# Where two layers meet in a four-layer graph network: half-width rows for the last group of counts, turns of three blocks, late rows straight into the table, weights by SyncE, a ring of ten places at the end

## The chip, the core and the metric

The kernel runs on one core of a Trainium2 chip. The metric is the device time of one execution in microseconds, as a median of three executions; beside it stands one profiled execution, whose trace is read below. TensorE is called PE here, its weight load PEld, VectorE DVE, ScalarE ACT, GpSimd POOL and SyncE SP; a q behind a name (SPq, ACTq) means that the engine's instruction stream issues a DMA.

## The reference

The graph has N = 6250 nodes and E = 100,000 edges, drawn at random and sorted by their target. Four graph networks run one after the other, each followed by a residual sum and a layer norm. The change touches the first and the last:

```python
# L0: four layers of width H = 256
te = silu(t[:, None] @ time_w1 + time_b1) @ time_w2 + time_b2
h = x @ in_w + in_b + te
deg = segment_sum(ones, dst_with_loops)
dinv = 1.0 / sqrt(deg)
norm = (dinv[src] * dinv[dst])[:, None]
for i in range(4):
    xw = h @ gcn_w[i]
    agg = segment_sum(xw[src] * norm, dst, num_segments=N) + gcn_b[i]
    h = h + agg
    r = silu(ln(h @ res_w1[i] + res_b1[i], res_g1[i], res_be1[i]))
    r = ln(r @ res_w2[i] + res_b2[i], res_g2[i], res_be2[i])
    h = h + r
out0 = silu(h @ out_w1 + out_b1) @ out_w2 + out_b2
# L1: segment_sum((x @ W + b)[src] * edge_weight, dst)
# L2: segment_sum(relu(concat(x[src], x[dst]) @ W_edge + b_edge), dst), then an MLP
# L3: like one layer of L0 with width 128, then a parametric relu
```

## The kernel before

**Sums over edges as matrix products.** The sum over edges is a product of a 6250 x 6250 matrix of counts (how many edges lead from node a to node b, plus the loops) with the table of rows. The counts lie in HBM as `cmat`, float16: 13 groups (`NGD`) of 500 target columns (`GD`), each row padded to 512; the last group has 250 columns, in rows of 512 as well. Nodes go in `NB` = 50 blocks of `PB` = 125. The table for a layer is `Y`, in SBUF: for each block two pieces (hi and lo) of the rows of h times dinv.

**Before the layers (0 to some 900 us).** Edges are matched with others of the same target group and source block, so that each cell of `cmat` is written once; POOL writes the counts with 784 indirect DMAs (L460, tiles of 128). SP zeroes `cmat` first, then `wmat`, the matrix of edge weights that L1 will read (13 groups of 13,312 KB): nine groups (`WEARLY`) in one go (L335), and the other four in 104 pieces of 512 KB between the ring loads of the layers (L392, every second chunk from chunk `WZ` = 30). Behind L335 in SP's queue stand the address table (L339) and the 50 stores of the first rows h0 (L345), which come out of a stage of PE, ACT and DVE with three buffers (L1229 writes h). The layers start when those stores have landed. Because POOL is still scattering then, SP waits in layer 0 before each group g until the tiles that group needs are placed (L378).

**The layers.** `layer0()` runs 4 layers of 13 windows W; window W = 13 l + g sums the columns of group g in layer l. A window has 25 chunks of 2 blocks: a ring load of 256 KB (SP, L386, four places), a widening cast to float32r (ACT, L670, `ringf`) and 8 matmuls (PE, L928), 200 a window. Window g works meanwhile on the four blocks of rows that window g-1 summed: each block is five items on PE (`p1`, `t1`, `uu`, `vv`, `t2`), one after every ten matmuls, with ACT evacuations and on DVE the function `slot()` between them (hs L1267, ts L1277, two layer norms, y_lo L1317). The finished rows are stored by ACT to `table_h` and, scaled, to `table_y` (L651, L653), through a ring `yst` of three. SP loads `table_y` into `Y` for the next layer (L371, `y_load`, four blocks a time) as soon as the last window of a layer has used those blocks.

**Where two layers meet.** Windows g = 12 of a layer and g = 0 of the next are called a meeting here: W12 and W13, W25 and W26, W38 and W39. Window 12 runs blocks 44 to 47, window 0 blocks 48 and 49. Every block must have come through `table_y` before window 0 reaches it: y_load 11 (blocks 44 to 47) stands at chunk 19, y_load 12 (48 and 49) at chunk 23. Window 0 also loads and multiplies `auxr` (L400, L677, L953), an auxiliary matrix of counts that `correct` folds into each window. Behind the last block's stores ACT issues the next layer's eleven weight loads (L514, L517, L520), which wait for h of that block.

**Weights of edges.** From window `WS` = 15 DVE weighs: per "quad" q (196 of them) four passes of L1361 over a slice `alike_r` and a row `w_row`, whose results POOL scatters into `wmat` (L499, four indirect DMAs a quad) before it loads the slices of quad q+2 (L476 and L478, two buffers each). `weigh_some` does one quad after an even block and two after an odd one, so six in a window of four blocks, in the meetings as well.

**The end.** After window 51 two blocks are left over with no window beside them, then `rest()` computes L1, L2 and L3. Its last stage goes over the 13 groups of `cmat` once more (PE L2124), from 65 ring loads of ten blocks (`CD` = 10, 1,280 KB, two places, L1641), widened by ACT (L1872, two of three) and POOL (L1712, one of three).

## Time and profile before

| | us |
|---|---|
| median of three executions (lowest, highest) | 6546.93 (6545.19, 6551.9) |
| the profiled execution | 6545.36 |
| its span in the trace | 6543.6 |
| PE busy | 5555.9 (85%) |
| DVE busy | 3039.8 (46%) |
| ACT busy | 2706.4 (41%) |
| POOL busy | 2800.0 (43%) |
| DMA traffic | 1329.62 MB, 203 GB/s on the mean |

Shares of the whole span average over stages with different limits: preparation, four layers, the three other networks. A stage is to be read by itself. "Idle before" names the last thing that the engine waited for. The granted clock of PE (PEclk) is given as a share of full speed, the DMA share as the mean busy share of the core's 16 DMA engines.

### The profile page before, as it was taken

The numbers are of one execution on the slowest core, as the hardware profiler recorded it, in microseconds if no ns is written. First come the engines' busy times: TensorE is split into PE (matmuls) and PEld (weight loads), VectorE is DVE, ScalarE is ACT, GpSimd is POOL, SyncE is SP. The second block draws the span as 40 slices with busy tenths as digits, with TensorE's granted clock in tenths as the row PEclk, the third lists the DMA queues.
The fourth block names the chain that finished last, engine by engine and source line by source line (L and its number), as shares of the span: only waits on it lengthen the run. The fifth ranks groups of instructions, "written<-read, shape, count | busy, mean of one in ns | idle before, by whom it ended". The sixth has DMA issues, their size and how long they took to land. (4 is left out here: it accounts for less than half of the span.)

```text
span 6543.6 us, 97048 instructions
## 1 busy us (share of the span) xinstructions
PE 5555.9 (85%) x27353; PEld 4317.3 (66%) x27354; DVE 3039.8 (46%) x11062; ACT 2706.4 (41%) x5299; POOL 2800.0 (43%) x3095
## 2 busy tenths in 40 slices
PE   1888279987889998899988999969998777777698
PEld 1336258876678887788876888744446666666576
DVE  6997224443336665366663665450003333333444
ACT  1892045544445554455544555420003222222565
POOL 2015576666205554255552554000002777777232
PEclk9996579998999999999999999979999999999899
DMA  8989947864757778676787666358995211121266
GB/s 342 418 317 384 369 123 249 259 213 123 196 162 218 216 216 239 194 217 217 219 236 196 198 201 190 117 116 287 311 309 189 53 52 53 52 53 52 86 249 237
DMA packets 590094, 1329.62 MB, mean 203 GB/s; under 512 B 117504, under 2 KB 236235, under 8 KB 556115
## 3 DMA queue, kind: packets, MB, share of 16 engines
q1 hardware_dynamic: 417277, 985.03, 46.0%
q0 software_dynamic: 110464, 192.06, 10.8%
q10 hardware_dynamic: 61958, 147.85, 6.4%
q8 instruction: 176, 2.88, 0.2%
q14 instruction: 219, 1.79, 0.1%
HBM read 902.31 MB, written 423.51 MB: 203 GB/s over the span
## 5 line engine op out<-in xcount | busy, mean ns | idle before, releaser
L928 PE MATMUL PSL<-ringf,Y 125*128 125x500 f32 (+1 forms) x10400 | 2620.1, 396 | 154.2 <-ACT ringf L670 154.2
L928 PEld LDWEIGHTS PSL<-ringf,Y 125*128 125x128 f32 x10400 | 1891.7, 191 | 472.4 <-ACT ringf L670 89.6
L670 ACT CAST ringf<-ring 125x1000 fp32r<-125x1000 f16 (+1 forms) x1300 | 1239.9, 993 | 455.1 <-DMA ring<-cmat 357.8
L499 POOL DMA_INDIRECT wmat<-w_val,w_at x784 | 790.8, 1009 | 1329.4 <-DVE alike_r L1361 1086.7
L460 POOL DMA_INDIRECT cmat<-cnt,idx x784 | 772.2, 985 | 533.7 <-DMA cmat<-cnt,idx 312.5
L1681 POOL DMA_INDIRECT G_late<-table_d,idx_ring_late x832 | 788.0, 947 | 258.0 <-issue 227.6
L1956 PE MATMUL PS<-HR_late,slots_late 125*128 x1664 | 386.0, 314 | 238.0 <-DMA G_late<-table_d,idx_ring_late 227.4
L2203 DVE TENSOR_TENSOR HR_late<-PS,HR_late 125x128 f32 x832 | 242.3, 291 | 674.5 <-PE PS L1966 469.7
L1277 DVE TENSOR_TENSOR ts<-PSL,r_b 125x256 f32<-125x256 f32 x200 | 85.0, 425 | 909.8 <-PE PSL L864 909.8
L1956 PEld LDWEIGHTS PS<-HR_late,slots_late 125*128 125x128 f32 x1664 | 251.3, 190 | 347.7 <-issue 343.4
L509 ACT ACTIVATE zs<-ts,nmr,R 125x256 f32<-125x256 f32 x200 | 120.2, 601 | 704.2 <-DVE nmr L1324 704.2
L1718 ACT ACTIVATE slots_late<-PS 128x512 f32<-128x512 f32 x208 | 124.3, 597 | 654.6 <-PE PS L1958 654.6
L509 ACT ACTIVATE junk_a<-PSL,one 128x128 bf16<-128x128 f32 (+2 forms) x784 | 339.9, 477 | 126.0 <-PE PSL L777 118.1
L1361 DVE SCALAR_TENSOR_TENSOR alike_r<-alike_r,w_row 128x256 bf16<-128x256 bf16 (+2 forms) x784 | 360.5, 520 | 17.9 <-DMA w_row<-w_pad 10.4
L2124 PE MATMUL PS<-ringf_late,Y_late 125*128 125x500 f32 (+1 forms) x1300 | 307.3, 389 | 65.7 <-ACT ringf_late L1872 52.2
L1127 DVE SCALAR_TENSOR_TENSOR junk_d<-PSL,mask 128x256 bf16<-128x256 f32 (+2 forms) x784 | 350.8, 520 | 26.1 <-DMA alike<-junk_d 16.1
L772 PE MATMUL PSL<-code_v,code_u 128*128 128x256 bf16 (+2 forms) x784 | 264.0, 348 | 75.0 <-DVE junk_d L1127 54.1
L1958 PE MATMUL PS<-G_late,ident 128*128 128x128 f32 x1664 | 324.6, 276 | 0.0
L2124 PEld LDWEIGHTS PS<-ringf_late,Y_late 125*128 125x128 f32 x1300 | 234.9, 192 | 122.2 <-issue 49.7
L2069 PE MATMUL PS<-A_late,HR_late 125*128 125x500 f32 (+1 forms) x652 | 272.8, 572 | 3.3 <-DMA A_late<-wmat 2.7
L2069 PE MATMUL PS<-HR_late 125*128 125x500 f32 (+1 forms) x648 | 268.2, 567 | 1.6 <-DMA HR_late<-wmat 1.6
L2289 DVE TENSOR_TENSOR A_late<-PS,A_late 125x512 f32<-125x512 f32 (+1 forms) x13 | 8.7, 671 | 542.1 <-PE PS L2055 542.1
(390 smaller groups left out, 8166.9 us busy)
## 6 DMA issues: line engine op xcount, KB each, us to landing
ring<-cmat SPq DMA_DIRECT2D x1300, 256.0 KB
wmat<-z SPq DMA_DIRECT2D x9, 13312.0 KB
A_late<-wmat SPq DMA_DIRECT2D x85, 1024.0 KB, 4.9
HR_late<-wmat SPq DMA_DIRECT2D x84, 1024.0 KB, 4.8
cmat<-z SPq DMA_DIRECT2D x13, 6400.0 KB, 63.9
ring_late<-cmat SPq DMA_DIRECT2D x65, 1280.0 KB
alike<-junk_d ACTq DMA_DIRECT2D x28, 2464.0 KB, 13.4
alike_r<-alike POOLq DMA_DIRECT2D x196, 352.0 KB
```

Source lines behind the costliest of these rows:

```text
L460: pool.indirect_dma_start(celem, bass.IndirectOffsetOnAxis(ap=idx[:, t:t + 1], axis=0), cnt[:, t:t + 1], None).then_inc(scattered[t % 4], 16)
L499: pool.indirect_dma_start(welem, bass.IndirectOffsetOnAxis(ap=w_at[:, q // 4 % 3, q % 4 * 4 + s:q % 4 * 4 + s + 1], axis=0), w_val[:, q % ...
L509: return nc.scalar.activation(out_, in_, f, **k)
L670: nc.scalar.copy(ringf[0:PB, q % RINGF, :, 0:width(W)], ring[0:PB, q % RING, :, 0:width(W)])\
L928: ins = nc.tensor.matmul(PS[:, 2 * (W % 2) + half, 0:width(W)], Y[0:PB, st, piece, half * 128:half * 128 + 128], ringf[0:PB, q % RINGF, st ...
L1127: v.scalar_tensor_tensor(junk_d[:, r % 2, t % RT // 4, at:at + n], PS[:, t % 4, 0:n], 0.0, mask[:, 0:n], ALU.is_equal, ALU.mult, accum_out ...
L1361: v.scalar_tensor_tensor(part, part, 1.0, (w_row0, w_row1)[k][:, s * 128:s * 128 + n], ALU.mult, ALU.mult, accum_out=w_val[:, q % 4, s:s + ...
L1681: pool.indirect_dma_start(G[:, k * d:(k + 1) * d], None, table, bass.IndirectOffsetOnAxis(ap=idx_ring[:, k:k + 1], axis=0))\
L1956: nc.tensor.matmul(PS[:, 6 + g % 2, j * D:(j + 1) * D], OHT[0:PB, g % 2, j, :], HR[0:PB, bass.ds(block_at(pe, word, j, D), D)], start=True ...
L1958: ins = nc.tensor.matmul(PS[:, 6 + g % 2, j * D:(j + 1) * D], ident[:, :], G[:, k * D:(k + 1) * D], start=False, stop=True)
L2069: ins = nc.tensor.matmul(PS[:, W % 2, 0:width(W)], node(HR, i, D), w_ring[c % RINGW][0:PB, k, 0:width(W)], start=(i == 0), stop=False)
L2124: ins = nc.tensor.matmul(PS[:, W % 2, 0:width(W)], Y3[0:PB, st, piece, :], ringf[0:PB, u % RINGL, st % CH, 0:width(W)], start=(st == 0 and ...
```

## The change

1. **Half-width rows.** `stride(W)` gives rows of 256 for the last group; its counts are read, scattered and given their diagonal by that stride, in the layers and at the end. A ring load of the last group is then 128 KB. Two more DVE operations compute the scatter's addresses.
2. **Turns of three blocks.** `turns(W)` lays down after which matmul which item stands. Window 12 takes three blocks (44, 45, 46), an item every 12 matmuls; window 0 takes three (47, 48, 49). After window 51 three blocks are left over.
3. **Late rows straight into the table.** Blocks from `KEPT` = 46 on are written by ACT and DVE into `Y` itself, when the last window has used that block; they have neither store to nor load from `table_y`. The last y_load takes two blocks and stands at chunk 16. PE waits for the writes of those blocks.
4. **Weights by SP.** The eleven loads leave ACT; SP issues four behind chunk 24 of window 0 (after a wait for h of the last block), four behind chunk 0 of window 1 and three behind its chunk 1. `gate_bias` in window 1 waits for all.
5. **Zeroing of `wmat`.** Five groups in one go in place of nine; 208 pieces of 512 KB (in place of 104) at the odd chunks of windows 1 to 11 and 14 to 20.
6. **Weighing.** From window 21 on in place of 15, two quads after every block, none in windows 12 and 0.
7. **The ring at the end.** Loads of two blocks (256 KB, and 128 KB for the last group) in ten places, in place of ten blocks in two places.

```diff
-CD = 10
+CD = 2
+RINGD = 10
@@
-WZ = 30
-WS = 15
-WEARLY = 9
+WS = 21
+WEARLY = 5
+KEPT = 46
+PACED = [(W, n) for W in range(1, 21) if W % 13 not in (0, 12) for n in range(1, 25, 2)]
@@
+def stride(W):
+    return 512 if W % NGD < NGD - 1 else 256
+def counts_of(cmat, W):
+    g = W % NGD
+    return bass.AP(cmat.tensor, g * 6400 * 512, [[NB * stride(g), 128], [1, NB * stride(g)]])
@@
+    def turns(W):
+        g = W % NGD
+        if g == 0:
+            return {10 * j + 9: (W, j) for j in range(16)} if W else {}
+        step, n = (12, 16) if g == NGD - 1 else (10, 20)
+        at = {step * j + 9: (W, j - 1) for j in range(1, n)}
+        if g > 1:
+            at[9] = (W - 1, 19)
+        return at
@@ sync, the loop over chunks
-                sp.dma_start(ring[:, q % RING, :, :],
-                             cmat[g * 6400:(g + 1) * 6400, :].rearrange("(p i) c -> p i c", i=NB)
-                             [:, CH * n:CH * n + CH, :]).then_inc(ring_ld[q % RING], 16)
-                if q >= WZ and (q - WZ) % 2 == 0 and (q - WZ) // 2 < (NGD - WEARLY) * NBW // 2:
-                    G, i = divmod((q - WZ) // 2, NBW // 2)
+                sp.dma_start(ring[:, q % RING, 0:CH * stride(W)], counts_of(cmat, W)[:, CH * n * stride(W):CH * (n + 1) * stride(W)])\
+                    .then_inc(ring_ld[q % RING], 16)
+                if (W, n) in PACED and PACED.index((W, n)) < (NGD - WEARLY) * NBW // 2:
+                    G, i = divmod(PACED.index((W, n)), NBW // 2)
@@
-                    if n == 19:
+                    if n == 16:
                         y_load(l, 11)
-                    if n == 23:
-                        y_load(l, 12)
+                    if n == NCHUNK - 1:
+                        sp.wait_ge(S.h2, NB * l)
+                        weights_in(l, 0)
+                if g == 1 and l > 0 and n < 2:
+                    weights_in(l, 4 + 4 * n)
@@ scalar
-            if g == 0 and t == 10:
+            if g == 0 and t == 15:
                 flush(l - 1)
-                if l < L:
-                    act.wait_ge(S.h2, NB * l)
-                    layer_weights(l)
                 return
@@
+            if b >= KEPT:
+                act.wait_ge(S.mdone, NCHUNK * (NGD * (B // NB + 1) - 1) + b // CH + 1)
+                act_fn(Y[0:PB, b, 0, :], hg[0:PB, W % 3, b % 4, :], ACT.Copy, scale=dinv[0:PB, b:b + 1]).then_inc(S.hi, 1)
+                return
@@ tensor
+                    elif st >= KEPT:
+                        pe.wait_ge(S.hi, NB * (l - 1) + st + 1)
+                        pe.wait_ge(S.lo, NB * (l - 1) + st + 1)
@@ vector
-        def weigh_some(W, b):
-            if W >= WS:
-                for _ in range(1 + b % 2):
+        def weigh_some(W):
+            if W >= WS and W % NGD not in (0, NGD - 1):
+                for _ in range(2):
@@ rest(), the last stage
-                if cc >= 2:
-                    widened(sp, CD // CH * (cc - 1) - 1)
-                    sp.wait_ge(ring_ld[cc % 2], 16 * (cc // 2))
+                if cc >= RINGD:
+                    widened(sp, CD // CH * (cc - RINGD + 1) - 1)
+                    sp.wait_ge(ring_ld[cc % RINGD], 16 * (cc // RINGD))
```

How the instructions move is seen at three places. On ACT, at the end of the last block in window 0 (layer 1 to layer 2; `yst` and `table_y` are the way through HBM, `w_a` to `c_gb` the weights), there stands before:

```order
L670 CAST ringf<-ring 125x2x500
L677 CAST auxf<-auxr 125x392
L651 DMA table_h<-hg 125x256
L653 DMA table_y<-yst 125x512
L514 DMA w_a<-in_L_gnn_res_w 128x2x256
L514 DMA w_b<-in_L_gnn_res_w 128x2x256
L514 DMA w_c<-in_L_gnn_gcn_w 128x2x256
L517 DMA r_b<-in_L_gnn_res_b 128x256 x2
L517 DMA r_g<-in_L_gnn_res_g 128x256
L517 DMA r_be<-in_L_gnn_res_be 128x256
L517 DMA r_gb<-in_L_gnn_gcn_b 128x256
L520 DMA c_g<-in_L_gnn_res_g 128x2x1
```

and in the changed kernel, whose lines have other numbers:

```order
L736 CAST auxf<-auxr 125x392
L572 ACTIVATE rT<-PSL,c_be,c_g 128x125 x2
L729 CAST ringf<-ring 125x2x500
L736 CAST auxf<-auxr 125x392
L710 DMA table_h<-hg 125x256
L572 ACTIVATE Y<-hg,dinv 125x256 x2
L710 DMA table_h<-hg 125x256 x2
L729 CAST ringf<-ring 125x2x500
```

The weight loads have left ACT, and the last rows go to `Y` where they went to `yst` and `table_y`.

On SP, at the step from window 0 to window 1 of that layer, before (`hg` is the load of h rows for the blocks of window 1):

```order
L386 DMA ring<-cmat 128x1024
L400 DMA auxr<-cmat 128x512
L371 DMA Y<-table_y 112x2x512
L371 DMA Y<-table_y 13x2x512
L386 DMA ring<-cmat 128x1024
L400 DMA auxr<-cmat 128x512
L386 DMA ring<-cmat 128x1024 x6
L358 DMA hg<-table_h 125x4x256
```

and changed, for layer 1, where zeroing still goes on (`wmat<-nought`):

```order
L447 DMA ring<-cmat 128x1024
L460 DMA auxr<-cmat 128x512
L419 DMA w_a<-in_L_gnn_res_w 128x2x256
L419 DMA w_b<-in_L_gnn_res_w 128x2x256
L419 DMA w_c<-in_L_gnn_gcn_w 128x2x256
L419 DMA r_b<-in_L_gnn_res_b 128x256
L447 DMA ring<-cmat 128x1024
L419 DMA r_b<-in_L_gnn_res_b 128x256
L419 DMA r_g<-in_L_gnn_res_g 128x256
L419 DMA r_be<-in_L_gnn_res_be 128x256
L419 DMA r_gb<-in_L_gnn_gcn_b 128x256
L447 DMA ring<-cmat 128x1024
```

The weights stand between the last ring load of window 0 and the first two of window 1.

On DVE, at the end of two successive blocks of an ordinary window with weighing, before (one group of `L1361` rows of 512, 384 and twice 256 columns is one quad):

```order
L1317 SCALAR_TENSOR_TENSOR yst<-hg,dinv,yst 125x256
L1361 SCALAR_TENSOR_TENSOR alike_r,w_val<-alike_r,w_row 128x512
L1361 SCALAR_TENSOR_TENSOR alike_r,w_val<-alike_r,w_row 128x384
L1361 SCALAR_TENSOR_TENSOR alike_r,w_val<-alike_r,w_row 128x256 x2
L1267 SCALAR_TENSOR_TENSOR hs<-PSL,dinv,hg 125x256
```

and changed:

```order
L1368 SCALAR_TENSOR_TENSOR yst<-hg,dinv,yst 125x256
L1412 SCALAR_TENSOR_TENSOR alike_r,w_val<-alike_r,w_row 128x512
L1412 SCALAR_TENSOR_TENSOR alike_r,w_val<-alike_r,w_row 128x384
L1412 SCALAR_TENSOR_TENSOR alike_r,w_val<-alike_r,w_row 128x256 x2
L1412 SCALAR_TENSOR_TENSOR alike_r,w_val<-alike_r,w_row 128x512
L1412 SCALAR_TENSOR_TENSOR alike_r,w_val<-alike_r,w_row 128x384
L1412 SCALAR_TENSOR_TENSOR alike_r,w_val<-alike_r,w_row 128x256 x2
L1317 SCALAR_TENSOR_TENSOR hs<-PSL,dinv,hg 125x256
```

Before, this single quad alternates with a pair; now the pair stands behind every block.

## Rows read from the trace of the kernel before

**Rows 1.** Stretches: us, busy PE PEld DVE ACT POOL, PEclk, DMA share, GB/s.

```profile
1278.00:1337.00 59.00, 59.00 (x274) 49.46 (x273) 27.52 (x102) 33.27 (x47) 33.62 (x34) 1.00 0.80 259
1711.00:1767.00 56.00, 44.53 (x289) 39.77 (x288) 27.61 (x105) 25.07 (x50) 0.00 (x0) 0.94 0.96 245
1767.00:1876.00 109.00, 82.00 (x430) 68.68 (x429) 20.27 (x75) 41.27 (x65) 0.00 (x0) 0.91 0.79 198
2525.00:2595.00 70.00, 50.08 (x295) 44.24 (x294) 39.03 (x154) 26.12 (x52) 32.27 (x38) 0.85 0.99 264
2595.00:2712.00 117.00, 84.98 (x429) 70.99 (x427) 29.11 (x115) 41.80 (x65) 26.38 (x31) 0.88 0.81 213
4196.00:4241.00 45.00, 37.78 (x267) 35.14 (x265) 25.25 (x99) 20.10 (x42) 0.00 (x0) 0.97 0.40 123
4241.00:4272.00 31.00, 15.64 (x36) 9.35 (x36) 16.76 (x68) 4.42 (x11) 0.00 (x0) 0.61 0.04 13
```

**Rows 2.** What SP issues ahead of the layers: start us, us, instruction, count.

```profile
438.18 335.94 SPq L335 DMA_DIRECT2D wmat<-z  x9
810.75 85.13 SPq L345 DMA_DIRECT2D table_h<-h  x50
```

**Rows 3.** Waits of DVE, 700 to 900 us: total, times, longest.

```profile
DVE h L1229 <- issue: 121.3, 30, 109.8
```

**Rows 4.** POOL's scatters of counts by stretch: us, busy (count), clock, DMA share, GB/s.

```profile
441.00:671.00 230.00, 120.22 (x117) 0.67 1.01 386
671.00:815.00 144.00, 80.29 (x83) 0.51 0.98 371
983.00:1386.00 403.00, 245.31 (x251) 1.00 0.79 254
1554.00:1643.00 89.00, 62.39 (x64) 0.85 0.34 98
```

**Rows 5.** Waits of ACT for the ring, windows 8 to 10 of layer 0.

```profile
ACT ringf L670 <- DMA ring<-cmat: 58.2, 6, 26.5
```

**Rows 6.** Waits of PE in the second meeting, 2525 to 2712 us.

```profile
PE PSL L928 <- ACT ringf L670: 25.9, 8, 13.4
PE PSL L883 <- ACT zs L509: 13.6, 6, 7.4
PE PSL L864 <- ACT hT L616: 9.8, 3, 5.3
```

**Rows 7.** Timeline of ACT behind the last block of that meeting: start us, us.

```profile
2672.37 0.90 ACTq L514 DMA_DIRECT2D w_a<-in_L_gnn_res_w  x1
...
2681.09 0.91 ACTq L520 DMA_DIRECT2D c_gb<-in_L_gnn_gcn_b  x1
```

**Rows 8.** Timeline of PE at the same place.

```profile
2683.17 2.04 PE L928 MATMUL PSL<-ringf,Y 125*128 125x500 f32 x4 [13.41 <-ACT ringf L670]
```

**Rows 9.** Timeline of DVE, one pair of quads and the next block.

```profile
2978.88 0.69 DVE L1361 SCALAR_TENSOR_TENSOR alike_r<-alike_r,w_row 128x512 bf16<-128x512 bf16 x1
...
2982.46 0.47 DVE L1267 SCALAR_TENSOR_TENSOR hs<-PSL,dinv,hg 125x256 f32<-125x256 f32 x1
...
2986.95 0.42 DVE L1277 TENSOR_TENSOR ts<-PSL,r_b 125x256 f32<-125x256 f32 x1 [3.56 <-PE PSL L864]
...
2993.26 0.69 DVE L1361 SCALAR_TENSOR_TENSOR alike_r<-alike_r,w_row 128x512 bf16<-128x512 bf16 x1
```

**Rows 10.** Timeline of POOL over the same pair.

```profile
2991.73 0.97 POOL L499 DMA_INDIRECT wmat<-w_val,w_at  x1 [1.91 <-DMA wmat<-w_val,w_at]
...
2993.27 0.57 POOL L478 DMA_DIRECT2D w_row<-w_pad  x1
```

**Rows 11.** DMA issues, 2890 to 3303 us: count, KB each, us to landing.

```profile
w_at<-w_addr POOLq DMA_DIRECT2D x10, 8.0 KB, 6.0
```

**Rows 12.** A stretch of the last stage (columns as in rows 1).

```profile
6243.00:6270.00 27.00, 25.41 (x115) 20.25 (x115) 10.12 (x32) 15.82 (x17) 8.93 (x9) 1.00 0.68 254
```

**Rows 13.** Waits of PE in the last stage, 6165 to 6543 us.

```profile
PE PS L2124 <- ACT ringf_late L1872: 18.4, 21, 2.2
```

More of the change, by code:

```diff
@@ L226, in layer0 @@
     prep.close()
-    ring = keep("ring", [128, RING, CH, 512], f16)
+    ring = keep("ring", [128, RING, CH * 512], f16)
     ringf = keep("ringf", [128, RINGF, CH, 512], f32r)
@@ L272, in layer0, with layer_weights, block_of, blocks_in @@
     block = ctx.enter_context(nc.Block())
+    def layer_weights(l):
+        return ([(dst[:, :, :], v.rearrange("(k p) n -> p k n", p=128))
+                 for dst, v in ((w_a, a.L0_gnn_res_w1[l, :, :]), (w_b, a.L0_gnn_res_w2[l, :, :]),
+                                (w_c, a.L0_gnn_gcn_w[l, :, :]))] +
+                [(dst[:, :], v.rearrange("(a n) -> a n", a=1).broadcast_to([128, H]))
+                 for dst, v in ((r_b1, a.L0_gnn_res_b1[l, :]), (r_b2, a.L0_gnn_res_b2[l, :]),
+                                (r_g2, a.L0_gnn_res_g2[l, :]), (r_be2, a.L0_gnn_res_be2[l, :]),
+                                (r_gb, a.L0_gnn_gcn_b[l, :]))] +
+                [(dst[:, :], v.rearrange("(c p) -> p c", p=128))
+                 for dst, v in ((c_g1, a.L0_gnn_res_g1[l, :]), (c_be1, a.L0_gnn_res_be1[l, :]),
+                                (c_gb, a.L0_gnn_gcn_b[l, :]))])
+    def turns(W):
[7 more added lines that the diff above has]
+        return at
+    def block_of(W, t):
+        l, g = divmod(W, NGD)
+        return (NB * l - 3 if g == 0 else NB * l + 4 * (g - 1)) + t // 5
+    def blocks_in(l, g):
+        if g == 0:
+            return range(NB * l - 3, NB * l)
+        return range(NB * l + 4 * (g - 1), NB * l + 4 * g - (g == NGD - 1))
+    def y_place(B):
+        return KEPT * (B // NB) + B % NB
     @block.sync
@@ L691, in item @@
                 act.wait_ge(S.weights_loaded, 16 * 11 * (l + 1))
-            first = NB * l - 2 if g == 0 else NB * l + 4 * (g - 1)
-            B, what = first + t // 5, t % 5
+            B, what = block_of(W, t), t % 5
             if what == 1:
@@ L708, in after_chunk @@
                 agg_out(W - 1)
-            if n == 1 and W:
-                item(W - 1, 19)
-            for t in range(19):
-                if (10 * t + 19) // (4 * CH) == n:
-                    item(W, t)
+            for at, (V, t) in turns(W).items():
+                if at // (4 * CH) == n:
+                    item(V, t)
         for q in range(NCHUNK * (WINDOWS + 1) + AHEAD):
@@ L889, in item @@
             l, g = divmod(W, NGD)
-            if W == 0 or (g == 0 and t >= 11) or (g == 0 and t == 10):
-                if W and g == 0 and t == 10:
-                    vv(NB * l - 1, False)
+            if g == 0 and t == 15:
+                vv(NB * l - 1, False)
                 return
-            first = NB * l - 2 if g == 0 else NB * l + 4 * (g - 1)
-            B, what = first + t // 5, t % 5
+            B, what = block_of(W, t), t % 5
             if what == 0:
@@ L933, in _ @@
                             ins.then_inc(S.mdone, 1)
-                        if (4 * st + 2 * piece + half) % 10 == 9:
-                            if W:
-                                if turn == 0:
-                                    item(W - 1, 19)
-                                else:
-                                    item(W, turn - 1)
-                                if turn == 0 and g == 1 and l:
-                                    gate_bias(l)
-                            turn += 1
+                        at = 4 * st + 2 * piece + half
+                        if at in given:
+                            item(*given[at])
+                        if at == 9 and g == 1 and l:
+                            gate_bias(l)
                 if g == 0:
@@ L960, in _ @@
                     correct(W - 1)
-        item(WINDOWS - 1, 19)
         correct(WINDOWS - 1)
-        for t in range(11):
-            item(WINDOWS, t)
+        for V, t in turns(WINDOWS).values():
+            item(V, t)
     @block.vector
@@ L1381, in _ @@
             if g == 0 and l > 0:
-                for b in range(4 * (NGD - 1), NB):
-                    slot(NB * (l - 1) + b)
-                    weigh_some(W, b)
+                for B in blocks_in(l, g):
+                    slot(B)
+                    weigh_some(W)
                 flush(l - 1)
@@ L1388, in _ @@
                     gate_bias(l)
-                for b in range(4 * (g - 1), 4 * g):
-                    slot(NB * l + b)
-                    weigh_some(W, b)
+                for B in blocks_in(l, g):
+                    slot(B)
+                    weigh_some(W)
             if g == 0 and l < L:
@@ L2410, in gnn @@
                  some([f"h_back{j}" for j in range(NH)], two), table_h, spill, *consts, cmat, wmat,
-                 some(["ring_ld0_late", "ring_ld1_late"], two), some(["aux_ld0_late", "aux_ld1_late"], two),
+                 some([f"ring_ld{j}_late" for j in range(RINGD)], two), some(["aux_ld0_late", "aux_ld1_late"], two),
                  some(["out_st0", "out_st1"], two), out, two)
```

72 lines of the change are left out of this document (34 added, 38 removed).

## The prediction

> **What bounds the kernel now.** I cut the span into the stretches that the change touches, since the shares of the whole mix stages with different limits. The first view is the table of stretches [rows 1]. An ordinary window of the layers takes 59.0 us and PE is busy for all of it at full clock, although the DMA share is already 0.80 (that window has zeroing beside it): its price can fall only by fewer matmuls. Where two layers meet it is otherwise. Windows 12 and 0 take 56 + 109 = 165 us the first time, with PE busy for 126.5, and 70 + 117 = 187 the second, with PE busy for 135 (the clock is down to 0.85, so the same matmuls also take longer). The third meeting repeats the second, within 1 us. In window 12 the DMA share is 0.96 and 0.99: these windows wait for transfers. The last window of layer 3 shows what window 12 is without table loads and weighing: 45 us at a share of 0.40, PE 37.8.
>
> The second view is SP's timeline and the waits ahead of the layers. Zeroing nine groups holds SP's queue for 336 us, up to 774; the stores of h0 stand behind it [rows 2], and the stage that makes h0 stops once for 109.8 us [rows 3]. The layers then start at 901, behind the last of those stores.
>
> The third view counts POOL's scatters by stretch [rows 4]. They are the other bound of layer 0. Targets are sorted, so group g needs about 784 x 500 (g+1) / 6250 = 62.7 (g+1) tiles. Windows 8 to 10 wait for them: ACT waits 58.2 us for ring loads, 26.5 at the longest [rows 5].
>
> **The change part by part.** Sums are made against the profiled 6545.4 us (span 6543.6 and 1.8 around it); the median shown is 1.6 above that.
>
> *Zeroing and the start of the layers.* Five pieces of 336 / 9 = 37.3 us end at about 625 rather than 774 in SP's queue. The stall of 109.8 goes, bar the end of the address table's move, and the layers could start some 100 us sooner. But then POOL is late. Scatters ran at 117 / 230 = 0.51 a us beside both zeroings, 83 / 144 = 0.57 beside the tail of the second, 251 / 403 = 0.62 beside ordinary windows, 64 / 89 = 0.72 where little else moved [rows 4]. From 671 to 801 (130 us) POOL now gets the last rate in place of the second: 0.15 x 130 = 20 tiles more, and that is all it gains. Up to group 11 (752 tiles) the path is set by the 784 scatters, not by the start. 20 tiles at 0.72 are 27 us. Against this go some 17 zero pieces that now fall beside windows 9 to 11 and slow the scatter there: I take 7 us. **Front: -20**; ends -44 (zeroing costs the scatter nothing) and -5 (windows 9 to 11 scatter at 0.62 throughout). Windows 14 to 20 get zeroing that they had not; windows with it ran at 59.0 [rows 1], so PE hides it. Should it show, at 1 us in each of seven windows it is +7.
>
> *Meetings.* (a) Weighing leaves windows 12 and 0. The first meeting has none and is 165.6 long, the others 186.5 [rows 1]: -21 each in meetings 2 and 3. (b) Window 12 goes from 56.7 to about 41: half the ring bytes (25 x 128 KB less), and three blocks rather than four. The window in layer 3 that has no table loads takes 44.3 with four blocks [rows 1]; a block's items are about 2.8 of PE, so 41.5. -15. (c) In window 0 the eleven weight issues are a hole of 9.7 us in ACT [rows 7], and PE stands for 13.4 [rows 8]. They leave; the final evacuation before them leaves PE about 3 of it: -10. (d) The third block in window 0 adds its items, +2.9. (e) `table_y` carries 4 blocks less each way, each 250 KB, 2 MB at some 213 GB/s is 9 us of transfer, of which PE waits for ring data a part: -3. (f) SP now waits for h of the last block ahead of 9.7 us of weight issues, and the first ring loads of window 1 are queued behind; four places of ring are 9 us of cover, and PE's `gate_bias` waits for all eleven: +6, ends 0 (cover suffices) and +13 (the whole hole of rows 8 comes back on SP). Sum of (b) to (f): -19. **Meetings: -19 - 40 - 40 = -99.** The ends are -60 (window 12 stays at 0.9 DMA share and gains only half of (b), with (f) at its end) and -125 (the waits of PE for zs and hT [rows 6], 23 us in meeting 2, go with the lower load too).
>
> On (c) the Trainium skill ("DMA: Bandwidth & Descriptors", section "Issuing engines are not separate DMA queues") speaks against expecting more than issue time from another engine: all issuers share the core's DMA rings' engines. Row and rule would give the same move of 9.7 us of issue, which (f) already charges to SP.
>
> *Weighing, two quads after every block.* This is the part that can cost. Weights have the same work as before, 196 quads, but in 98 blocks rather than 131. The slices have two buffers, so quad q+2 is loaded only when POOL has scattered quad q. From the first pass of a pair to the issue of the second load after it are 2993.27 - 2978.88 = 14.4 us [rows 9, 10], of which 1.9 are a wait for a landing; a small load of that queue lands 6.0 after its issue [rows 11]. So the slices for the second quad of the next pair are there 12.5 + 6.0 = 18.5 us after the pair began. Before, a single quad lay between pairs, and two blocks (29.5 us) were there for that trip. Now the period P of pairs has to satisfy 2P = 18.5 + 1.8 + S: the trip, the last quad's own passes (half of the 3.6 from 2978.88 to 2982.46), and the block's chain on DVE up to its next weighing, S = 2993.26 - 2982.46 = 10.8 [rows 9]. P = 15.55, against 59.0 / 4 = 14.75 for PE: +0.8 a block. Some 8 of the 98 (first pairs of a row of windows) go free: 90 x 0.8 = **+72**. The lower end is 0 to +20: S holds a wait of 3.56 for PE [rows 9], and where DVE is late, this can shrink by more than the 1.6 that is missing in 2P. The upper end: with the 1.9 counted in, 2P = 33.0, P = 16.5, +1.75 x 90 = +158. I take the middle value since it comes straight from the rows.
>
> *The end.* A window of the last stage takes 27.0 with PE busy 25.4 [rows 12], and the greatest wait is for ACT's casts, 18.4 us in all [rows 13]: these stand when a load of ten blocks is not there. Smaller pieces in as many bytes of buffer come earlier and free their places sooner. 1.6 x 12 = 19, of which I leave 5 for the group's evacuation; the first piece of 256 KB is there some 2 us before one of 1,280, and the last group moves half the bytes: -4. **End: -18**, ends -25 and -10.
>
> Here the Trainium skill ("DMA: Bandwidth & Descriptors", section "Bandwidth") speaks against the change: it asks for DMAs of 1 MiB or more to come within 75% of peak. The trace's 256 KB loads ran, among other traffic, at 259 GB/s in an ordinary window [rows 1], as fast as the last stage's 254 with 1,280 KB [rows 12]; by the row nothing is lost, by the rule the ring would fall short of what it has.
>
> *After window 51* three blocks are left over rather than two. The stretch of 31 us with PE busy half holds two blocks [rows 1]: one more costs about 11.2, and window 51 gives back 2.8 for its items and 3.7 for its lighter ring: **+5**.
>
> Costed at nothing: two DVE operations of address arithmetic (hidden by scatters at 0.5 a us; uncovered, below 2 us); waits of PE for rows written into `Y` (blocks 46 to 49 are read last in window 0, behind the last evacuation; uncovered, one evacuation, 3 us a meeting).
>
> Sum: -20 - 99 - 18 + 72 + 5 = -60, so 6485.4 on the profiled execution, and 6487 as a median.
>
> **The rivals.** A change within 0.2% (13 us) can't be told from none.
>
> *A. The pairs throttle the windows more.* Each wait of DVE for slices delays hs, then PE's items, and PE has no slack at all. For: the trip of 18.5 exceeds P, the rows' other end gives +158; landings vary. Against: DVE waits for PE 3.56 a block. With P = 16.5 the sum is -60 + 86 = +26: 6573. It passes into slower at P = 16.3, that is when the trip is over 20 us. This one ends on the other side.
>
> *B. The pairs cost nothing.* The slack of DVE swallows all: -60 - 72 = -132, 6415. For: DVE waits for PE in every block. Against: the trip, which the slack doesn't shorten.
>
> *C. The front gives all of its 100 us.* That needs POOL to scatter at 0.72 from 801 on, in place of 0.62; then -80 more: 6407. Against: windows 8 to 10 already wait for it, with POOL never idle long.
>
> *D. Window 12 and 0 stay bound.* The clock of 0.85 and the waits for zs and hT [rows 1, 6] are of the blocks' chains, not of bytes, and a three-block window 0 has more of them. Then the meetings give only (a) and half of (b), -60: 6526.
>
> *E. The ring of small pieces is slower.* At 213 GB/s, what a meeting's 256 KB loads had [rows 1], 6.55 MB a window need 30.8 us rather than 27.0: +46 in place of -18, 6551. This is what the page's rule of 1 MiB would bring. Against: the row with 259.
>
> **How the numbers follow.** My forecast 0.48, A 0.14, B 0.17, C 0.04, D 0.13, E 0.04. The predicted time is the forecast's. For faster by over 0.2%: the forecast, B, C and D nearly whole, less a little for two bad cases together: 0.80. Slower by over 0.2%: most of A, 0.11. Within: 0.09. The range leaves out the far half of A and C: 6408 to 6552. The forecast's own range is 6455 to 6525.
>
> **What would show it.** Front: the stall of h gone from the waits, the first ring load near 800, but window 11 starting only 20 us sooner, and longer waits of ACT for the ring from window 7 on. Meetings: about 146 us each, no wait of 13 us on PE in window 0, window 12 near 41, its DMA share below 0.9, a short wait in window 1 at `gate_bias`. Weighing: windows 21 to 24, 27 to 37 and 40 to 50 at some 62 us in place of 59, DVE waiting for `w_row` once a block and PE for hs or hT behind it. End: the waits for `ringf_late` nearly gone, windows near 25.8. Wrong would be the prediction above all if windows with weighing take 59.0 (B) or over 65 (A), or if SP's weight issues open a gap in window 1 as wide as the one they close.

## The result and the profile after

The changed kernel takes 6562.18 us (median of 20 executions, 6545.22 to 6580.15) against 6546.41 (20 executions, 6536.65 to 6559.65): the ratio is 1.0020, 95% interval 1.0012 to 1.0029. It is slower by 16 us, about 0.2%, where 6487 and a gain of 60 was forecast. The profiled execution after is the longest of the twenty, 6580.15 (span 6578.3), so the traces differ by 35 us and the medians by 16.

Where the 35 us are is read from the ends of the windows (ACT's first copy of a window's sum, `aggT`). All sums of windows below are worked out this way. The first row of the table is contained in the second.

| part | before | after | difference | forecast |
|---|---|---|---|---|
| first ring load | 901.2 | 790.5 | -110.7 | -100 |
| end of window 11's sum | 1710.6 | 1676.2 | -34.4 | -20 |
| three meetings | 165.6, 186.5, 186.6 | 158.2, 160.2, 161.0 | -59.3 | -99 |
| windows 21-24, 27-37, 40-50 | 1533.0 | 1697.5 | +164.5 | +72 |
| window 51 | 44.3 | 37.1 | -7.2 | -6.5 |
| on to the first group's end in the last stage | 1977.4 | 1976.2 | -1.2 | +11 and a first load of -2 |
| the other twelve groups | 314.7 | 285.7 | -29.0 | -16 |

The rest (+1) is in windows 14 to 20 and behind the last group. Every part but the stretch behind window 51 went the way that was forecast. The one part that costs was mis-sized by more than the whole forecast gain.

Each row comes from one execution, and two rows are at their high end here. The four runs below that keep this weighing in the changed kernel have 1688.5 to 1695.1 for the same 26 windows, and four that do the same work in the meetings have 468.9 to 470.9 for the three meetings, where this trace has 1697.5 and 479.4. The first meeting of the kernel before, 165.6 here, is 163.2 and 170.9 in two runs that change nothing up to there. So a difference of some 10 us in such a sum, or of some 5 in one meeting, is not settled by a pair of traces.

**Stretches of the changed kernel** (columns as in [rows 1]): window 12 and window 0 twice, window 51, two windows with weighing, two groups of the last stage.

```profile
1676.00:1725.00 49.00, 40.94 (x276) 37.54 (x275) 22.17 (x82) 24.60 (x48) 0.00 (x0) 0.97 0.89 222
1725.00:1834.00 109.00, 88.33 (x445) 74.19 (x445) 26.10 (x98) 42.69 (x68) 0.00 (x0) 0.89 0.72 187
2520.00:2573.00 53.00, 42.33 (x273) 38.51 (x272) 25.66 (x97) 23.92 (x47) 11.43 (x13) 0.94 0.98 246
2573.00:2680.00 107.00, 84.80 (x446) 71.20 (x444) 26.16 (x99) 43.10 (x69) 0.00 (x0) 0.93 0.72 183
...
4268.00:4305.00 37.00, 33.90 (x252) 31.80 (x250) 19.03 (x75) 18.62 (x39) 0.00 (x0) 1.00 0.27 78
...
2382.00:2452.00 70.00, 62.13 (x274) 51.36 (x273) 41.83 (x166) 33.53 (x48) 41.44 (x49) 0.95 0.68 203
3698.00:3759.00 61.00, 59.18 (x272) 48.88 (x271) 39.59 (x161) 31.57 (x43) 42.66 (x50) 1.00 0.73 210
6281.00:6306.00 25.00, 24.31 (x113) 20.25 (x113) 11.57 (x32) 17.05 (x18) 9.77 (x10) 1.00 0.95 331
6306.00:6330.00 24.00, 24.00 (x113) 20.05 (x112) 11.51 (x32) 16.02 (x17) 8.50 (x9) 1.00 0.84 276
```

The reader sees three things. The windows with weighing take 61 to 70 us at a DMA share of only 0.7, DVE busy for 40 to 42 and POOL for 41 to 43 of 61 to 70. PE has its 59 us of work as before and stands for the rest; no other engine and no transfer is full, which points to a chain. Window 12 has become shorter, but its DMA share is still 0.89 and 0.98. The last stage has PE busy throughout.

**The chain in the weighing windows** shows in the waits from 2743 to 3408 us (engine, line, what was waited for: total, times, longest):

```profile
PE PSL L906 <- DVE hs L1317: 54.6, 25, 6.5
```

```profile
DVE alike_r L1412 <- DMA w_row<-w_pad: 71.3, 34, 6.8
```

```profile
POOL wmat L562 <- DVE alike_r L1412: 133.1, 69, 8.7
POOL wmat L562 <- issue: 70.6, 210, 1.9
POOL wmat L562 <- DMA wmat<-w_val,w_at: 32.4, 41, 2.6
```

DVE stands for slices (165.5 us in the whole kernel, 10.4 before), hs comes late, PE stands for it. A single instance, DVE's timeline, and behind it POOL's for the loads in between:

```profile
2924.36 0.68 DVE L1412 SCALAR_TENSOR_TENSOR alike_r<-alike_r,w_row 128x512 bf16<-128x512 bf16 x1
...
2948.39 0.69 DVE L1412 SCALAR_TENSOR_TENSOR alike_r<-alike_r,w_row 128x512 bf16<-128x512 bf16 x1 [6.82 <-DMA w_row<-w_pad]
...
2963.05 0.69 DVE L1412 SCALAR_TENSOR_TENSOR alike_r<-alike_r,w_row 128x512 bf16<-128x512 bf16 x1
```

```profile
2938.10 0.97 POOL L562 DMA_INDIRECT wmat<-w_val,w_at  x1 [2.60 <-DMA wmat<-w_val,w_at]
2939.08 0.58 POOL L539 DMA_DIRECT2D alike_r<-alike  x1
2939.64 0.58 POOL L541 DMA_DIRECT2D w_row<-w_pad  x1
```

A pair began at 2924.36; POOL reached the second load for the next pair at 2939.64, held up for 2.6 us by the landing of an earlier scatter; DVE could weigh it at 2948.39, 8.8 us after the load's issue. The trip is 24.0 us where 18.5 was taken, and the next pair begins 14.7 us behind the late quad.

**Ahead of the layers**, SP's timeline, the answer to [rows 2], and ACT's waits for the ring in windows 6 to 10, the answer to [rows 5]:

```profile
449.41 180.49 SPq L392 DMA_DIRECT2D wmat<-z  x5
694.70 0.35 SPq L396 DMA_DIRECT2D w_addr<-wt  x1
715.32 70.98 SPq L402 DMA_DIRECT2D table_h<-h  x50
```

```profile
ACT ringf L729 <- DMA ring<-cmat: 172.7, 15, 37.7
```

The stall of 109.8 in front of h is gone. What it freed is paid out as waits further on: 172.7 us where 58.2 stood, since POOL has placed the last groups only some 30 us sooner. Windows 6 to 10 take 86 to 95 us.

### The profile page after: what moved, and what is told of

Its sections match the earlier page's. It is cut to its first block and busy times, and to the rows that moved or that the text cites. A ratio compares the mean times of both kernels' runs of the same rounds, so it can differ in the third digit from the quotient of the medians.

```text
span 6578.3 us, 97619 instructions
## 1 busy us (share of the span) xinstructions
PE 5577.2 (85%) x27325; PEld 4325.0 (66%) x27354; DVE 3055.0 (46%) x11064; ACT 2709.2 (41%) x5299; POOL 2809.6 (43%) x3095
## 5 line engine op out<-in xcount | busy, mean ns | idle before, releaser
L980 PE MATMUL PSL<-ringf,Y 125*128 125x500 f32 (+1 forms) x10400 | 2652.3, 400 | 205.6 <-ACT ringf L729 205.0
L980 PEld LDWEIGHTS PSL<-ringf,Y 125*128 125x128 f32 x10400 | 1912.9, 193 | 531.1 <-issue 149.0
L1412 DVE SCALAR_TENSOR_TENSOR alike_r<-alike_r,w_row 128x256 bf16<-128x256 bf16 (+2 forms) x784 | 363.4, 522 | 171.0 <-DMA w_row<-w_pad 165.5
L823 PE MATMUL PSL<-code_v,code_u 128*128 128x256 bf16 (+2 forms) x756 | 251.6, 343 | 58.2 <-DVE junk_d L1177 52.7
L670 ACT COPY hT<-PSL 128x250 f32<-128x250 f32 x200 | 73.5, 368 | 466.1 <-PE PSL L906 466.1
```

The lines of the kernel that those rows point to most:

```text
L980: ins = nc.tensor.matmul(PS[:, 2 * (W % 2) + half, 0:width(W)], Y[0:PB, st, piece, half * 128:half * 128 + 128], ringf[0:PB, q % RINGF, st ...
L1412: v.scalar_tensor_tensor(part, part, 1.0, (w_row0, w_row1)[k][:, s * 128:s * 128 + n], ALU.mult, ALU.mult, accum_out=w_val[:, q % 4, s:s + ...
```

## The experiments

Each was timed in five rounds beside the kernel before, on the same chip. Three chips were used, so kernels are compared by their ratios to the kernel before and not by their microseconds. Ratios have 95% intervals; the changed kernel stands at 1.0020. A window's or a meeting's time comes from one trace each. In the first run the slices are loaded ahead of the scatters:

```diff
+            if q + 2 < NQ:
+                group_in(q + 2)
             for s in range(4):
                 pool.wait_ge(S.w_sums, 4 * q + s + 1)
...
-            if q + 2 < NQ:
-                group_in(q + 2)
```

> The changed kernel with one move on POOL: the slices of quad q+2 are loaded as soon as DVE has weighed quad q, ahead of the four scatters of q in place of behind them. Theory 1 (the trip through POOL sets the period of the pairs): the trip from the first pass of a pair to the issue of the next pair's second load falls from 13.5 to about 8.5 us, so 2P = 8.5 + 6 + 1.8 + 10.8 = 27 and P = 13.6, below PE's 14.75: windows with weighing go back to 59 to 60 us from a mean of 65.3, DVE's waits for w_row (165 us) vanish, and the kernel gains 140 to 160, to about 6405. Theory 2 (the engines themselves are too full with two quads a block: 3.6 us of DVE ahead of hs in each block, 53% to 60% of POOL): the waits for w_row go but PE goes on waiting for hs; windows stay at 63 or more and the gain is below 60.

Measured: 6420.48 us, ratio 0.981 (0.9795 to 0.9825), some 137 below the changed kernel. The same 26 windows take 1558.9 in place of 1697.5. Waits from 2695 to 3301 us, of DVE and of PE:

```profile
DVE alike_r L1412 <- DMA w_row<-w_pad: 28.2, 20, 3.4
```

```profile
PE PSL L906 <- DVE hs L1317: 12.6, 13, 2.2
```

```profile
2355.00:2415.00 60.00, 59.66 (x275) 49.51 (x274) 41.78 (x167) 33.56 (x48) 42.40 (x51) 1.00 0.75 237
```

The last row is a window with eight quads: DVE and POOL do as much work as before this move, and it takes 60.0. So the engines were not too full; the order of POOL's queue made the trip. DVE's waits for slices fall from 71.3 to 28.2 us in ten windows and do not vanish, as had been expected, and 26 us over the 26 windows stay.

**The pairs alone.** In the kernel before:

```diff
-WS = 15
+WS = 21
@@
-            if W >= WS:
-                for _ in range(1 + b % 2):
+            if W >= WS and W % NGD not in (0, NGD - 1):
+                for _ in range(2):
```

> The kernel before with only the weighing changed: from window 21, two quads after each block, none in windows 12 and 0. If each part's price stands by itself: +164 in 26 windows, less some 21 us in each of the meetings of layers 1 to 2 and 2 to 3: about +120, 6665. If the pairs are dear only beside the rest of the change (more zeroing, the weights on SP), it is below +60.

Measured: 6666.8 us, ratio 1.0176 (1.0163 to 1.0189), +115. The windows take 1695.5, as in the changed kernel within 2 us, and the second and third meeting, 174.1 and 172.5, give 12 and 14 back rather than 21 each. The first reading holds: the price is the pairs' own.

**Single and double blocks in turn.** In the changed kernel, with weighing from window 14 and nine groups zeroed in one go:

```diff
-WS = 21
-WEARLY = 5
+WS = 14
+WEARLY = 9
@@
-                for _ in range(2):
+                for _ in range(1 + b % 2):
```

> The changed kernel with one quad after an even block and two after an odd one, from window 14 on, still none in windows 12 and 0; so that zeroing ends in time, nine groups are zeroed in one go as before. Theory 1 (only pairs in successive blocks are dear): windows with weighing take 59.0 as before, -164 for them, and +32 for the nine groups (the price that this part had alone): about 6430. Theory 2 (part of the 164 is of the windows' new load): above 6470.

Measured: 6443.91 us, ratio 0.9848 (0.9834 to 0.9861). One of its windows:

```profile
2331.00:2390.00 59.00, 59.00 (x274) 49.47 (x273) 37.89 (x151) 33.27 (x47) 32.11 (x38) 1.00 0.71 216
```

59.0 again, and 1533.5 for the 26 windows, with DVE's waits for slices down to 2.7 us in ten of them. Together with the first run this settles the cause: more time for the trip removes the price wholly, a shorter trip removes all but 26 us of it.

**Nine groups in one go** in the changed kernel (`WEARLY = 9`, one number):

> The changed kernel with nine groups zeroed in one go as before, and the other four in 104 pieces in windows 1 to 9. Theory 1 (the scatters set the pace of layer 0): the layers start 110 us later but windows 6 to 10 wait less, so the end of window 11 is only about 34 later: +34, 6596. Theory 2 (the pieces that now stand in windows 10 to 20 cost as much as the early start gives): within 10 of the changed kernel.

Measured: 6594.21 us, ratio 1.0067 (1.0051 to 1.0082), +31 on the changed kernel by the ratios. The ring starts at 904.5 and window 11 ends at 1708.4, 32 later than in the changed kernel. The front is worth about 32, not 110.

**Zero pieces away from the scatters.** On the kernel of the first run:

```diff
-PACED = [(W, n) for W in range(1, 21) if W % 13 not in (0, 12) for n in range(1, 25, 2)]
+PACED = ([(W, n) for W in range(1, 5) for n in range(1, 25, 2)] +
+         [(W, n) for W in (11, 14, 15, 16, 17, 18, 19, 20) for n in range(1, 25) if n % 6])
```

> The kernel with the slices loaded first (6420), and of its 208 zero pieces only 48 in windows 1 to 4; the other 160 go to windows 11 and 14 to 20, twenty in each. Theory 1 (zero pieces slow the scatters that layer 0 waits for): between windows 5 and 10 the scatters run at 0.72 a us or more in place of 0.65, the end of window 11 comes 30 to 60 us sooner, and windows 14 to 20 stay at 59: about 6375. Theory 2 (the scatter runs at POOL's own pace): window 11 ends where it did, and if twenty pieces a window are too much for the transfers, the kernel is slower than 6420.

Measured: 6431.78 us, ratio 0.9833 (0.9819 to 0.9847), against 0.981 without the move. POOL's scatters beside windows 6 to 10 (us, busy (count), clock, DMA share, GB/s), first in the kernel of the first run, then here; and one of its windows with twenty pieces:

```profile
1166.00:1607.00 441.00, 297.41 (x305) 0.85 0.53 170
```

```profile
1168.00:1594.00 426.00, 302.24 (x310) 0.86 0.37 106
2052.00:2114.00 62.00, 59.63 (x276) 49.44 (x275) 27.25 (x104) 33.91 (x49) 0.00 (x0) 1.00 0.91 307
```

305 / 441 = 0.69 scatters a us became 310 / 426 = 0.73, and window 11 ends 9 us sooner, although zeroing has left these windows altogether. POOL's waits in that stretch of this run show why it is no more:

```profile
POOL cmat L524 <- issue: 82.9, 272, 0.3
POOL cmat L524 <- DMA cmat<-cnt,idx: 41.1, 38, 2.5
```

Only 41.1 of the 426 us are waits for an earlier scatter to land; the rest is POOL's scatters themselves and the gaps in which it issues them. Against the gain windows 14 to 20 take 425.0 in place of 415.4. Both theories hold in part, and nothing is gained.

**The ring at the end alone**, in the kernel before (`CD = 2`, `RINGD = 10` and the indices that follow from it):

> The kernel before with only the ring of the last stage changed: loads of two blocks in ten places. Theory 1 (pieces come when they are wanted): windows of 25 us in place of 27, and 25 to 29 us off the kernel, to about 6520. Theory 2 (the gain seen in the last stage is that of the half-width rows and of a different start): below 10.

Measured: 6504.36 us, ratio 0.9936 (0.9922 to 0.9949), about -42. Twelve groups take 288.8 in place of 314.7, and the trace has 13 us less up to the end of the first group. The first matmul of this stage, in the kernel before and here:

```profile
6160.22 2.00 PE L2124 MATMUL PS<-ringf_late,Y_late 125*128 125x500 f32 x4 [33.89 <-ACT ringf_late L1872]
6151.99 2.00 PE L2125 MATMUL PS<-ringf_late,Y_late 125*128 125x500 f32 x4 [33.95 <-ACT ringf_late L1873]
```

PE stands for the same 33.9 us before it, so the smaller first load brings the start no nearer. From this matmul to the group's end it is 57.7 us before and 50.1 here: these 8 are the ring's, and the other 5 lie ahead of the stage, where the pairs' run, with the old ring, has 4 of them too. The gain is more than the first theory's 25 to 29, and the half-width rows add 3 us to it (285.7).

**Weights back on ACT**, in the changed kernel:

```diff
-                    if n == NCHUNK - 1:
-                        sp.wait_ge(S.h2, NB * l)
-                        weights_in(l, 0)
-                if g == 1 and l > 0 and n < 2:
-                    weights_in(l, 4 + 4 * n)
@@
                 flush(l - 1)
+                if l < L:
+                    act.wait_ge(S.h2, NB * l)
+                    for dst, v in layer_weights(l):
+                        act.dma_start(dst, v).then_inc(S.weights_loaded, 16)
```

> The changed kernel with the eleven weight loads back on ACT, behind the last evacuations of window 0; SP waits for nothing there. Theory 1 (the issue time on ACT was a hole for PE, on SP it is covered by the ring): PE stands some 12 us again at each of the three meetings, window 0 grows by 8 to 10 and window 1 gives back at most 2: +18 to +30 against the changed kernel (which stands at 1.002 of before), about 6585. Theory 2 (window 0 is bound by the transfers of the table, and a hole late in it is caught up): within 6.

Measured: 6569.28 us, ratio 1.0039 (1.0026 to 1.0052). The intervals of the two kernels overlap a little; the ratios put this run 12 us above the changed kernel, below what the first theory asks and above the second's. PE's timeline, of this run and of the changed kernel at the same place of meeting 1:

```profile
1817.71 2.03 PE L979 MATMUL PSL<-ringf,Y 125*128 125x500 f32 x4 [7.91 <-ACT ringf L724]
```

```profile
1818.05 1.61 PE L980 MATMUL PSL<-ringf,Y 125*128 125x500 f32 x4 [2.40 <-ACT ringf L729]
...
1828.99 2.06 PE L980 MATMUL PSL<-ringf,Y 125*128 125x500 f32 x8 [0.85 <-ACT ringf L729]
```

The hole is there, 7.9 us in place of 2.4, but the three meetings take 158.7, 162.2 and 160.9: with 481.8 only 2 us more than the changed kernel's 479.4, and 11 to 13 more than the 469 to 471 of the other traces. So this part is worth between 2 and some 13 us in all three meetings; neither theory is confirmed.

**Without the table's bytes**, in the changed kernel. Each load moves two partitions in place of 125; the kernel leaves out nearly all of the table's transfers, so that most of the table of later layers stays as it was:

```diff
-            for p, m in ((0, 112), (112, PB - 112)):
+            for p, m in ((0, 1), (112, 1)):
```

> The changed kernel in which each load of table_y moves two rows of the partitions in place of 125, so that most of the table of layers 1 to 3 is left as it was: it leaves out the transfers of 31 MB, with all else in place. Theory 1 (windows 12 and 0 are bound by bytes, 1 MB of table beside each second or fourth chunk): window 12 falls from 49 to 54 to about 41 and window 0 from 107 to about 93, together 20 to 25 us a meeting and 60 to 75 in all. Theory 2 (the chains of the three blocks and the flush set these windows): below 20 in all.

Measured: 6488.91 us, ratio 0.9911 (0.9896 to 0.9926), some 71 below the changed kernel. Windows 12 and 0 of meeting 1, and window 12 of meeting 2 with one of PE's waits in it:

```profile
1671.00:1713.00 42.00, 38.32 (x275) 35.39 (x274) 21.80 (x81) 23.97 (x48) 0.00 (x0) 1.00 0.45 132
1713.00:1800.00 87.00, 82.44 (x448) 70.28 (x446) 26.61 (x100) 43.39 (x68) 0.00 (x0) 0.96 0.56 171
2484.00:2532.00 48.00, 40.33 (x273) 36.91 (x273) 25.76 (x97) 24.48 (x48) 11.21 (x13) 0.96 0.57 166
```

```profile
PE PSL L906 <- DVE hs L1317: 4.5, 1, 4.5
```

42 and 87 in place of 49 and 109; the meetings sum to 399.2, 80 less (70 against the traces with 469). All items of the three blocks, the flush and the weights are in it. So loading the table holds the two windows: it takes 23 of the 30 us of this meeting in window 0, where seven loads of 1 MB stand at chunks 0 to 12. Window 12 of the second and third meeting still takes 48: its first block waits 4.5 us for hs, behind the last quads of the window before.

**Full rows for the last group**, in the changed kernel (`stride` returns 512 always; the two DVE operations left out):

> The changed kernel with rows of 512 for the last group as before, all else as changed. Theory 1 (window 12 is bound by bytes): 25 x 128 KB = 3.2 MB more at some 240 GB/s is 13 us in each of three meetings, 6 in window 51 and 6 in the last group at the end: +50, 6610. Theory 2 (the ring's share is hidden and the table alone sets window 12): below +20.

Measured: 6578.16 us, ratio 1.0054 (1.004 to 1.0068), +22 by the ratios. The meetings take 501.5, +22 on the changed kernel's trace and +31 on the other traces, and window 12 is 58 and 63:

```profile
1673.00:1731.00 58.00, 44.16 (x277) 40.04 (x275) 22.24 (x82) 24.79 (x47) 0.00 (x0) 0.90 0.96 236
2516.00:2579.00 63.00, 46.70 (x272) 41.88 (x271) 25.49 (x96) 24.53 (x47) 10.83 (x14) 0.87 1.00 258
```

9 us a window 12 rather than the first theory's 13, so the ring's bytes are not hidden there; over the whole kernel +22 is nearer the second theory. Window 51 is unchanged at 37.1, so what it gained came from its fourth block's leaving and not from its ring.

**The table's loads further apart**, on the kernel of the first run:

```diff
-                if g == NGD - 1 and l < L - 1 and n in (9, 13, 17, 21):
-                    y_load(l + 1, (n - 9) // 4)
+                if g == NGD - 1 and l < L - 1 and n in (13, 17, 21):
+                    y_load(l + 1, (n - 13) // 4)
@@
-                    if n % 2 == 0 and n <= 12:
-                        y_load(l, 4 + n // 2)
-                    if n == 16:
-                        y_load(l, 11)
+                    if n in (0, 2, 4, 7, 9, 11, 13, 15, 18):
+                        y_load(l, 3 + (0, 2, 4, 7, 9, 11, 13, 15, 18).index(n))
```

> The kernel with the slices loaded first (6420), in which the loads of table_y are laid further apart: three in window 12 (chunks 13, 17, 21) in place of four, nine in window 0 at chunks 0, 2, 4, 7, 9, 11, 13, 15, 18 in place of eight at 0 to 12 and 16. Theory 1 (windows 12 and 0 wait for bytes in their first and last thirds while the DMA engines stand half idle in the second half of window 0): both windows together fall by 5 to 15 us at each of three meetings, about 6395. Theory 2 (the table comes too late for PE then, or the bytes cost the same wherever they stand): within 8 of 6420 or slower.

Measured: 6417.4 us, ratio 0.9821 (0.9807 to 0.9834). The meetings fall from 469.8 to 459.0, unevenly (by 7.1 and 4.2 us, and +0.4 in the third) and below what was expected, and the kernels' ratios, 0.981 and 0.9821, can't be told apart. Window 0 now has its bytes more evenly, 102 us at a share of 0.81:

```profile
1715.00:1817.00 102.00, 86.64 (x449) 72.54 (x447) 26.40 (x99) 42.94 (x69) 0.00 (x0) 0.92 0.81 210
```

Two more kernels have these loads: one with 1, 2, 2, 2 quads a window from window 17, and seven groups in one go, and the alternating one.

> The last one with 1, 2, 2, 2 quads after the four blocks of a window, from window 17 on, and seven groups zeroed in one go in place of five, so that zeroing ends in time. Theory: what is left of the price of the pairs with the slices loaded first (26 us over 26 windows) goes by two thirds, -17, and two more groups ahead of the layers cost half of what four did, +16: level with the last one, within 8. If a block with one quad lets the queue recover wholly, windows stand at 59.0 and the kernel is 5 to 10 faster.

Measured: 6431.26 us, ratio 0.9831 (0.9817 to 0.9844), level with the last as far as the intervals tell. Window 11 ends at 1694.8, 26 later than there (16 was expected), and the weighing windows take 1549.7, 7 less (17 was expected).

> The kernel with alternate weighing from window 14 and nine groups zeroed in one go (6444), with the loads of table_y laid apart as in the run above. The meetings must give what they give there, since nothing else differs in them: 5 to 15 us each, about 6415. If they give nothing here, the gain there was the pairs'.

Measured: 6424.55 us, ratio 0.9822 (0.9808 to 0.9835), where 0.9848 stood without the loads apart; the meetings take 460.4 in place of 470.2. The same 10 us come with another weighing, and the three traces with the loads apart have 459.0 to 460.4 where none of the others is under 468.9, so they are the loads'.

Three versions stand at 0.981 to 0.982, that is some 120 us below the kernel before. The smallest step from the changed kernel to there is the first: two lines moved on POOL.

## Why the prediction was wrong

**The front** was right in mechanism and near in size: the stall gone, the layers at 790, and POOL's scatters taking most of it back. -20 was forecast with ends -44 and -5; the trace shows -34.4 and the run with nine groups 31 to 32. Of the rival that the whole 100 come through nothing is left.

**The meetings** were mis-sized, -59.3 in place of -99 (some -70 by the other traces). Of the 40 us that are short, 32 lie in the three windows 12, which take 48.8, 53.6 and 54.2 where 41.5 was forecast. One step that failed is "The window in layer 3 that has no table loads takes 44.3 with four blocks [rows 1]; a block's items are about 2.8 of PE, so 41.5": I put window 12 at the time of a window that has no table, as if halving the ring's bytes were enough. The run without the table's bytes gives 42.0 for window 12 of the first meeting, and 80 us less for the three meetings together; in the other two it gives 48, so there the table is one half of what was missed, and the quads left over from the window before show beside it. (a), the weighing that leaves, was mis-sized too: I took the whole difference between the first meeting and the others for it, 21 us each, and the run with the pairs alone gives back 12 and 14. The rows' part of (b) is there: full rows bring 22 us back. For (c), -10 for the weights' hole, and (f), +6 for SP's share of them, the forecast came to -12 in three meetings, and the run with the weights on ACT leaves anything from -2 to -13: PE stands 5.5 us less in meeting 1, and how much of that becomes time is not settled. PE's wait at `gate_bias` is 0.76 us in meeting 1, as in the kernels whose weights come from ACT.

The Trainium skill ("DMA: Bandwidth & Descriptors", section "Issuing engines are not separate DMA queues") states that the DMAs of all engines run on the same 16 DMA engines, and that issuing them from several engines saves only the sequencer's time for it. The runs agree as far as they go: the eleven issues take 5.5 us on ACT in meeting 1 of the run that puts them back, and the whole difference is 2 to 13 us over three meetings.

**Weighing** is the term that decided, and the step that failed is its trip: +164.5 where +72 was taken. The formula was right in kind, 2P = trip + 1.8 + 10.8, and its upper end, +158, was nearly met. For the trip I had 18.5, with the 1.9 us in which POOL waits for a landing [rows 10] taken out as an accident of that instance. With pairs in every block POOL waits there at 41 places in ten windows, 32.4 us. In the trace after, about 60 pairs of 95 whose second quad came late had a trip of 19.6 on the mean (13.6 to the issue of the load, 6.1 from there to the weighing), which gives P = 16.1; measured over the 95 pairs, P is 16.4 to 16.5. So the trip accounts for a good half of the 0.9 us a pair that was missing. The rest is not explained by the formula: at the end of a window the load takes 8 to 9 us to the weighing and the next pair follows 14.7 us after the late quad, not 12.6, as in the instance above. P all but met rival A's 16.5. Its condition ("the trip is over 20 us") was near, and it had 0.14. The rival that the pairs cost nothing is excluded. The slack that it counted on did not shrink: in the ten windows of the waits above DVE still stands 3.65 us a block for PE, against the 3.56 of [rows 9]:

```profile
DVE ts L1327 <- PE PSL L915: 146.1, 40, 5.9
```

The sum: with +164 for +72 and -59 for -99, the forecast of -60 turns into +72; the front gives 14 more than its term, the end 23 and window 51 with its leftover block 1: +34, where the traces differ by 35.

**The end** gave more than forecast: 29 us in twelve groups and, by the run with this part alone, 13 up to the first group's end, in place of 18 in all. Of these 13 the first group has 8, by fewer waits between its matmuls; the 2 us that I gave to an earlier first piece are not there, since PE begins after the same wait of 33.9 us. The leftover block after window 51, forecast at 11.2, hides in this: the stretch to the first group's end is level (-1.2). From window 51's end to the first matmul of the last stage it is 1919.7 us before and 1926.7 after, so one block more cost some 7 in this pair of traces, and the first group gave 8.

The Trainium skill's rule for 75% of peak, DMAs of 1 MiB or more ("DMA: Bandwidth & Descriptors", section "Bandwidth"), did not decide here: the stretch 6281 to 6306 moves 331 GB/s at a share of 0.95 with loads of 256 KB.

**The zero pieces** in windows 14 to 20 were free as forecast (414.6 for seven windows against 413.9).

## What to carry to other kernels

When work moves so that it comes more often, price the trip of its buffers, not its busy time: from the use of one buffer to the next use of the same one, with every wait that stands in another engine's queue in between. A wait in that trip is to be counted in, not taken out, and a load should stand ahead of everything in its queue that it doesn't depend on. Before a hole of an engine is closed, leave out the bytes beside it once, to see whether the window is held by transfers: here the table's loads were worth 70 to 80 us in three meetings, the weights' hole 2 to 13. And compare several traces before a difference of a few microseconds is believed.

## What the runs showed that was not expected

In layer 3 the windows with pairs take 60 to 61 and 65 to 68 us in turn, and the long wait for slices (4.5 to 5.5 us between the two quads of a pair) stands mostly at the last block of every second window. The step to the next pair is then longer (20 to 22 us), which lets the slices catch up. Why it is every second window stays open.

Scatters of one element a partition went at 0.51 a us beside zeroing at 386 GB/s and at 0.73 at 106 GB/s; more than a third of the DMA traffic less (170 to 106 GB/s) brought them only from 0.69 to 0.73. The fastest stretch seen is the changed kernel's from 671 to 790 us, 90 scatters in 119 us, 0.76 a us at 74 GB/s.
